# Segment mean of a graph kernel: three 16-bit parts per feature and one 16-bit one-hot per node block, in place of two fp32r parts and a pair of fp32r one-hots

## The chip, the cores and the metric

The kernel runs on one core of one Trainium2 chip. The metric is device microseconds of that core, the median of several executions. Traces come from one profiled execution each. In the text PE is TensorE, DVE is VectorE, ACT is ScalarE, POOL is GpSimd and SP is SyncE. Each engine has an instruction queue that also executes register operations, branches and loads of table words; the profile calls that queue PEldq, DVEq, ACTq.

## The reference

There are 3125 nodes with 16 features and 100000 edges, sorted by their destination `dst` (dense at low numbers, thin at high ones). Four layers follow each other, each with a residual and a layer norm. The change lies in the first one, a mean of the edges' features over the edges that end in a node:

```
dst = edge_index[1]
sums = segment_sum(edge_attr, dst, num_segments=nb_node)
counts = segment_sum(ones, dst, num_segments=nb_node)
denom = where(counts > 0, counts, 1)
x = layernorm(x + sums / denom[:, None])
```

The other three layers (an edge-conditioned convolution in two passes, a second edge network, and two graph convolutions) stay as they are.

## The kernel before

The edges are padded to 98 supertiles of 1024 edges (8 tiles `t` of 128 edges on the partitions), taken as 49 pairs. The nodes are 25 blocks of 128. A segment sum is a product: a one-hot matrix (128 edges by the 128 nodes of a block) is the stationary operand, the edges' values are the moving one, and the sums of all blocks collect in PSUM, 64 columns for each block `c` (`psf[:, c*64 ...]`). Since `dst` is sorted, a supertile touches one or two blocks. Setup works out a table of first block, last block and running count, `win` by supertile and `win2` by pair; `load_window` (L258) loads a word of it into registers on each engine, and a loop over the blocks (`Fori(lo, hi)`) has register bounds.

Each feature is kept exact to fp32 by splitting it: ACT copies the fp32 features (`ea16`) to fp32r (`vals`, high part, L431), POOL subtracts that from the original for the low part (L360), and a column of ones between them counts the edges: 34 columns. SP loads `ea16` (L295), two supertiles ahead. Four supertiles of `vals` are in flight.

DVE makes the one-hots: in `pair_onehots` (loop L876), for each block that a *pair* touches, one fp32r one-hot of 1024 elements for each of the pair's two supertiles (L881), into two fixed buffers `oh_r[:, h]`. PE, in `pair_windows` (loop L506), waits for each and issues 8 matmuls on it (L512), 16 for a block. The word of the next pair is loaded by L258; the outer loop closes at L558, the wait for the low parts is L553, and a small matmul on zeros (L555) hands the pair's `vals` back. Semaphores `oh_ready` and `oh_used` count by block, so that DVE may be one block ahead of PE.

The semaphore chain at the end of the stage: PE's last matmul (L562), then a chain of DVE instructions on the 25 blocks (L941 to L951: counts, means, sum of the parts, residual, layer norm), and the store of the node table, which the gathers of the next layer wait for.

The queues matter below: which register operations stand before which instruction. In the stage before, stationary and moving operands of the matmuls have fixed addresses, and the output address is the same for all 16 matmuls of a block.

Of the kernel before, what the change touches and what calls it, by code (L numbers as in the profile page):

```python
# [5 lines left out]
ALU = mybir.AluOpType  # L6
# [9 lines left out]
P = 128  # L16
N = 3125
E = 100000
D = 16
# [17 lines left out]
WPAIR = [[6, 6], [2, 6]]  # L37
EH = 64
MP = [2 * (MF + 1), 2 * D]
QUADS = PAIRS // 2  # L40
# [17 lines left out]
def build(nc, a):  # L58
    with ExitStack() as ctx:
        def sb(name, shape, dt=F32):  # L60
            return ctx.enter_context(nc.sbuf_tensor(name, shape, dt))

        def sem(name):
            return ctx.enter_context(nc.semaphore(name))
# [3 lines left out]
        with nc.sbuf_tensor("big", [P, 2, T, NH * MP[0]], F32R) as big, nc.sbuf_tensor("oh5", [P, 2, T, CW], F32R) as oh5:  # L68
# [4 lines left out]
            .rearrange("p b (t n) -> p b t n", t=T)  # L73
        sb("rest", [P, 2 * T * (NH * MP[0] + CW) - NC * SUP - T * GW])
        dst_i = sb("dst_i", [P, NSUP, T], I32)
# [33 lines left out]

        ea16 = sb("ea16", [P, 2, T, D])  # L110
        vals = sb("vals", [P, 4, T, 2 * (D + 1)], F32R)
        oh_r = oh5[:, 1, :, :].rearrange("p t n -> p (t n)")[:, 0:2 * SUP]\
# [89 lines left out]

        oh_ready = [[sem(f"oh_ready{p}_{h}") for h in range(2)] for p in range(4)]
        oh_used = [[sem(f"oh_used{p}_{h}") for h in range(2)] for p in range(4)]
        row_used = [sem(f"row_used{p}") for p in range(4)]
        ea_in = [sem(f"ea_in{b}") for b in range(2)]
        ea_cp = sem("ea_cp")
        ea_lo = sem("ea_lo")
# [56 lines left out]
        def _(sp):  # L265
# [25 lines left out]

            with sp.Fori(0, PAIRS) as i:
                for b in range(2):
                    sp.wait_ge(ea_lo, i * 2 + b + 1)
                    sp.dma_start(ea16[:, b, :, :].rearrange("p t f -> p (t f)"),  # L295
                                 e16[bass.ds(i * 2 + b, 1), :, :].rearrange("o p f -> p (o f)")).then_inc(ea_in[b], 16)

# [51 lines left out]
        def _(pool):  # L349
# [5 lines left out]

            pool.sem_inc(ea_lo, 2)

            def split_low(s, b, n):
                pool.wait_ge(ea_cp, s + 1)
                nc.gpsimd.tensor_tensor(vals[:, n, :, D + 1:2 * D + 1], ea16[:, b, :, :],  # L360
                                        vals[:, n, :, 0:D].bitcast(F32), ALU.subtract).then_inc(ea_lo, 1)

            with pool.Fori(0, QUADS) as i:
                for n in range(4):
                    split_low(i * 4 + n, n % 2, n)
            for n in range(2):
                split_low(NSUP - 2 + n, n, n)

# [44 lines left out]
        def _(act):  # L413
# [13 lines left out]
            root(rn_root, rn[:, :, :].rearrange("p s t -> p (s t)"))  # L427
            def split_high(s, b, n, seen):
                act.wait_ge(ea_in[b], seen * 16)
                act.wait_ge(row_used[0], s + 1)  # L430
                nc.scalar.activation(vals[:, n, :, 0:D], ea16[:, b, :, :], ACT.Copy).then_inc(ea_cp, 1)  # L431

            with act.Fori(0, QUADS) as i:
                for n in range(4):
                    split_high(i * 4 + n, n % 2, n, i * 2 + n // 2 + 1)
            for n in range(2):
                split_high(NSUP - 2 + n, n, n, PAIRS)
            act.wait_ge(s_par, 16 * 23)
# [60 lines left out]
        def _(pe):  # L499
# [44 lines left out]
            pe.sem_inc(row_used[0], 4)  # L544
            pe.sem_inc(row_used[1], 2)
# [3 lines left out]
            for bk in range(4):  # L549
                zero_bank(bk)  # L550
            def mean_step(j, k):
                pe.wait_ge(ea_cp, j * 2 + 2)
                pe.wait_ge(ea_lo, j * 2 + 4)  # L553
                pair_windows(0, j, lambda b, t: vals[:, 2 * k + b, t, :], lambda c: psf[:, bass.ds(c * 64, 2 * (D + 1))])
                nc.tensor.matmul(ps[:, 6, 0:32], zeros[:, 0:P], zeros[:, 0:32], start=True, stop=True)\  # L555
                    .then_inc(row_used[0], 2)

            with pe.Fori(0, QUADS) as i:  # L558
                for k in range(2):
                    mean_step(i * 2 + k, k)  # L560
            mean_step(PAIRS - 1, 0)
# [190 lines left out]
        def _(dve):  # L752
# [24 lines left out]
            link(V.memset(ones[:, :], 1.0))  # L777
            link(V.memset(vals[:, :, :, D:D + 1].bitcast(F32), 1.0))
            link(V.memset(vals[:, :, :, 2 * D + 1:2 * D + 2].bitcast(F32), 0.0))
            link(V.memset(parts[0][:, :, :, MF:MF + 1].bitcast(F32), 1.0))  # L780
# [40 lines left out]
            for w in range(4):  # L821
                for h in range(2):
                    dve.sem_inc(oh_ready[w][h], BIAS)
            link(V.memset(sv[:, :], 1.0))
            V.memset(sm[:, :], 0.0).then_inc(s_setup, 1)
# [58 lines left out]

            with dve.Fori(0, PAIRS) as i:
                pair_onehots(0, i)

# [64 lines left out]
            dve.sem_inc(s_node, 1)  # L952

            for l in range(2):
                p = l
# [387 lines left out]
```

## Time and profile before

| | |
|---|---|
| median of 3 runs | 4364.35 us (4363.77 to 4371.9) |
| profiled execution, its own time | 4369.29 us |
| its span, first to last instruction | 4367.5 us |
| segment-mean stage, first to last matmul | 73.0 to 336.4 us |
| one-hots of the stage (DVE) | 146 of 1024 elements |
| matmuls of the stage (PE) | 1168 of 34 columns |
| mean granted TensorE clock | 0.906 |

The rest of the span, from 336.4 us on, is the work of the layers that the diff leaves alone, apart from two short DVE instructions. A row of a source line lists each kind of instruction of that line with its count, the minimum, median and maximum of its duration in ns, and the first and last start in us. The durations do not hold the time between an instruction's end and the next one's start in its queue.

### The profile page before, as it was taken

The numbers are of one execution on the slowest core, as the hardware profiler recorded it, in microseconds if no ns is written. First come the engines' busy times: TensorE is split into PE (matmuls) and PEld (weight loads), VectorE is DVE, ScalarE is ACT, GpSimd is POOL, SyncE is SP. The second block draws the span as 40 slices with busy tenths as digits, with TensorE's granted clock in tenths as the row PEclk, the third lists the DMA queues.
The fourth block names the chain that finished last, engine by engine and source line by source line (L and its number), as shares of the span: only waits on it lengthen the run. The fifth ranks groups of instructions, "written<-read, shape, count | busy, mean of one in ns | idle before, by whom it ended". The sixth has DMA issues, their size and how long they took to land.

```text
span 4367.5 us, 92806 instructions
## 1 busy us (share of the span) xinstructions
PE 3568.2 (82%) x27877; PEld 3016.5 (69%) x27878; DVE 3444.2 (79%) x6087; ACT 2056.7 (47%) x2171; POOL 2951.8 (68%) x2849
## 2 busy tenths in 40 slices
PE   3997999999999699999999957777766666666665
PEld 3995888888888477777777757777755555555554
DVE  7667999999999688888888878888756777566676
ACT  0106999999999599999999900000000000000000
POOL 1325777777777477777777657766437777477776
PEclk9999999999999799999999977777668888688887
DMA  4002111111111321111111111111011111111111
GB/s 51 26 19 24 24 24 24 24 24 24 24 24 23 23 29 31 30 31 30 31 30 31 23 29 30 28 27 25 13 22 34 33 33 33 23 34 33 33 33 24
DMA packets 260307, 121.63 MB, mean 28 GB/s; under 512 B 165614, under 2 KB 222450, under 8 KB 260278
## 3 DMA queue, kind: packets, MB, share of 16 engines
q1 hardware_dynamic: 172470, 90.58, 8.5%
q0 software_dynamic: 87808, 30.68, 7.0%
q8 instruction: 16, 0.26, 0.0%
q14 instruction: 13, 0.11, 0.0%
HBM read 119.25 MB, written 1.78 MB: 28 GB/s over the span
## 4 chain that ended last, share of the span: by engine, by line
PE 31%; POOL 30%; issue 21%; DVE 11%; DVEq 2%; DMA 1%; ACT 1%; SPq 1%; POOLq 0%; ACTq 0%
POOL gb L384 15%; POOL gb L374 15%; PE ps L581 9%; PE ps L597 9%; PE ps L512 7%; PE ps L587 2%; DVE oht L1139 2%; DVE oh L881 1%; ACT v L490 1%; DVE xt L970 1%; PE ps L528 1%; DMA gb<-table,idx 1%; PE ps L703 1%; DVE gb L1174 1%; DVE v L1153 1%
## 5 line engine op out<-in xcount | busy, mean ns | idle before, releaser
L384 POOL DMA_INDIRECT gb<-table,idx x1568 | 1615.6, 1030 | 554.6 <-issue 418.1
L374 POOL DMA_INDIRECT gb<-table,idx x1176 | 1256.4, 1068 | 592.1 <-issue 354.0
L581 PE MATMUL ps<-big,oh 128*128 128x290 f32 (+1 forms) x7840 | 1263.5, 308 | 1.6 <-DVE big L1010 1.6
L581 PEld LDWEIGHTS ps<-big,oh 128*128 128x128 f32 x7840 | 1068.9, 190 | 124.7 <-DVE big L1010 2.2
L597 PE MATMUL ps<-w,ht 128*128 128x320 f32 x3136 | 1008.3, 444 | 95.5 <-DVE xt L970 93.9
L451 ACT ACTIVATE oh<-iota_f,src_n 128x640 fp32r<-128x640 f32 x1372 | 1024.7, 815 | 0.0
L454 ACT ACTIVATE oh<-oh,ones 128x2560 fp32r<-128x2560 f32 (+1 forms) x392 | 849.4, 2167 | 12.7
L597 PEld LDWEIGHTS ps<-w,ht 128*128 128x128 f32 x3136 | 557.3, 191 | 356.7 <-DVE xt L970 165.4
L970 DVE TENSOR_TENSOR xt<-ps,gb 128x640 f32<-128x640 f32 x784 | 642.5, 820 | 90.7 <-PE ps L597 25.6
L703 PE MATMUL ps<-tabb,oht 128*128 128x240 bf16 x3920 | 527.7, 294 | 110.2 <-DVE mk L1209 98.2
L978 DVE TENSOR_REDUCE msg<-xt 128x80 f32<-128x1280 f32 (+1 forms) x392 | 580.4, 1481 | 0.0
L495 ACT ACTIVATE hh<-t 128x400 f32<-128x400 f32 x2 | 1.1, 536 | 1160.5 <-DVE t L1263 1160.5
L869 DVE TENSOR_TENSOR oh_b<-dst_f,iota_f 128x512 bf16 (+1 forms) x488 | 316.5, 689 | 271.0 <-PE ps L737 229.4
L703 PEld LDWEIGHTS ps<-tabb,oht 128*128 128x128 bf16 x3920 | 400.1, 108 | 184.1 <-DVE mk L1209 123.7
L881 DVE TENSOR_TENSOR oh<-dst_f,iota_f 128x1024 fp32r (+1 forms) x292 | 351.4, 1224 | 139.4 <-PE ps L512 100.6
L1010 DVE TENSOR_TENSOR big<-parts,oh_h 128x1160 fp32r<-128x1160 f32 (+1 forms) x392 | 426.2, 1087 | 0.2
L650 PE MATMUL ps<-tabb,oht 128*128 128x80 bf16 x5880 | 299.1, 231 | 66.0 <-DVE mk L1168 63.0
L650 PEld LDWEIGHTS ps<-tabb,oht 128*128 128x128 bf16 x5880 | 292.7, 120 | 71.7 <-DVE mk L1168 67.8
L1139 DVE TENSOR_SCALAR oht<-eat,pid_c 128x1024 bf16<-128x1024 f16 x735 | 327.6, 490 | 18.0 <-DMA eat<-vtab 16.9
L490 ACT ACTIVATE v<-v 128x384 fp32r<-128x384 f32 x98 | 51.2, 523 | 566.2 <-DVE v L1154 460.9
L1209 DVE TENSOR_TENSOR mk<-ps,oh_h 128x480 bf16<-128x480 f32 x392 | 255.2, 651 | 54.8 <-PE ps L703 53.9
L512 PE MATMUL ps<-vals,oh 128*128 128x34 f32 x1168 | 258.8, 376 | 27.4 <-DVE oh L881 23.9
(212 smaller groups left out, 2576.5 us busy)
## 6 DMA issues: line engine op xcount, KB each, us to landing
gb<-table,idx POOLq DMA_INDIRECT x2744, 2.3
eat<-in_eat SPq DMA_DIRECT2D x196, 192.0 KB, 2.4
eat<-vtab SPq DMA_DIRECT2D x147, 256.0 KB
ea<-in_edge_attr SPq DMA_DIRECT2D x98, 64.0 KB, 1.8
idx<-in_dst SPq DMA_DIRECT2D x196, 4.0 KB, 1.5
idx<-in_src SPq DMA_DIRECT2D x147, 4.0 KB, 1.5
ea<-in_edge_attr SPq DMA_DIRECT2D x1, 784.0 KB, 19.4
table<-tabb SPq DMA_DIRECT2D x2, 300.0 KB, 4.4
```

Source lines behind the costliest of these rows:

```text
L374: nc.gpsimd.indirect_dma_start(out=gb[:, b, t, 0:tabw[p]], out_offset=None, in_=tabs[p], in_offset=bass.IndirectOffsetOnAxis(ap=idx[:, b, ...
L384: nc.gpsimd.indirect_dma_start(out=gb[:, b, t, 0:tabw[p]], out_offset=None, in_=tabs[p], in_offset=bass.IndirectOffsetOnAxis(ap=idx[:, b, ...
L451: nc.scalar.activation(oh5[:, b, t, :], iota_f[:, 0:CW], ACT.Abs, bias=src_n[:, bass.ds(s, 1), t]).then_inc(a_abs[l], 1)
L454: nc.scalar.activation(oh5[:, b, t0:t1, :], oh5[:, b, t0:t1, :].bitcast(F32), ACT.Relu, bias=ones[:, 0:1], scale=-1.0).then_inc(a_done[l], 1)
L512: mm = nc.tensor.matmul(out, oh_r[:, h, t, :], rhs_of(h, t), start=False, stop=False, skip_group_check=True)
L581: mm = nc.tensor.matmul(out, oh5[:, b, t, c * P:(c + 1) * P], big[:, b, t, 0:W], start=False, stop=False, skip_group_check=True)
L597: mm = nc.tensor.matmul(ps[:, WPAIR[l][t // 2 % 2] + c, 0:MJ * D], ht[:, b, (t // 2) * P:(t // 2 + 1) * P], w2[l][:, c, :], start=True, st ...
L650: mm = nc.tensor.matmul(ps[:, 5 + g, u * AW:(u + 1) * AW], oht[:, k, c, e:e + P], tabk[:, c, part, :, :], start=(c + part == 0), stop=(c = ...
L703: mm = nc.tensor.matmul(ps[:, 5 + g % 3, u * GW:(u + 1) * GW], oht[:, k, c, e:e + P], tabc[:, c, :, :], start=(c == 0), stop=(c == NC - 1) ...
L970: V.tensor_tensor(pv, wv, repeat(xin, 2, J_), ALU.mult).then_inc(p_done[l], 1)
L978: V.tensor_reduce(msg[:, b, 4 * h:4 * h + 4, 0:J_], pv, AX.X, ALU.add).then_inc(r_done[l], 1)
L1010: V.tensor_tensor(big[:, b, 4 * h:4 * h + 4, 0:NH * MP[l]].rearrange("p t (h f) -> p t h f", h=NH), repeat(parts[l][:, b, 4 * h:4 * h + 4, ...
```

## The change

It replaces pairs by supertiles in the stage's one-hots, and fp32r by bf16:

- DVE loops over 98 supertiles with the table `win`. For each block of a supertile it makes one bf16 one-hot of 1024 elements, into slot `turn = (off + c) & 3` of a ring of four (`oh_f`). To compare in 16 bits, the node numbers are held as fp16 less 1600 (`iota_h`, `MID`), and `dst_f` is lowered by `MID` for the stage and raised again after it.
- Each feature is split in three bf16 parts: high (ACT), rest = original less high (POOL, in place in `ea16`, fp32), mid = bf16 of the rest (ACT), low = rest less mid (POOL). With the ones column that is 49 columns. ACT and POOL take a pair (256 elements) in one instruction, and four pairs are in flight, with four `ea16` buffers and four loads under way.
- PE loads the words of both supertiles of a pair, waits for the pair's low parts, and for each supertile and block issues 8 matmuls whose stationary operand lies in the ring slot `turn`.
- The closing chain on DVE has one more addition (the third part).

```
-            def mean_step(j, k):
-                pe.wait_ge(ea_cp, j * 2 + 2)
-                pe.wait_ge(ea_lo, j * 2 + 4)
-                pair_windows(0, j, lambda b, t: vals[:, 2 * k + b, t, :], lambda c: psf[:, bass.ds(c * 64, 2 * (D + 1))])
+            def mean_step(j, r):
+                bounds = [load_window(pe, j * 2 + b) for b in range(2)]
+                pe.wait_ge(ea_lo, j + (R + 1))
+                for b in range(2):
+                    lo, hi, off = bounds[b]
+                    with pe.Fori(lo, hi) as c:
+                        turn = pe.snap((off + c) & (R - 1), min_val=0, max_val=R - 1)
+                        pe.wait_ge(om_ready, off + c + 1)
+                        for t in range(T):
+                            mm = nc.tensor.matmul(psf[:, bass.ds(c * 64, 3 * D + 1)],
+                                                  oh_f[:, bass.ds(turn, 1), t, :].rearrange("p o n -> p (o n)"),
+                                                  vals[:, r, b, t, 0:3 * D + 1], start=False, stop=False, skip_group_check=True)
+                        mm.then_inc(om_used, 1)
...
-            with dve.Fori(0, PAIRS) as i:
-                pair_onehots(0, i)
+            with dve.Fori(0, NSUP) as s:
+                lo, hi, off = load_window(dve, s)
+                with dve.Fori(lo, hi) as c:
+                    turn = dve.snap((off + c) & (R - 1), min_val=0, max_val=R - 1)
+                    dve.wait_ge(om_used, off + c + 1)
+                    oh = oh_f[:, bass.ds(turn, 1), :, :].rearrange("p o t n -> p (o t) n")
+                    V.tensor_tensor(oh, bc(one_sup(dst_f, s), P), repeat(iota_h[:, bass.ds(c * P, P)], 1, T),
+                                    ALU.is_equal).then_inc(om_ready, 1)
...
+            link(V.tensor_scalar(iota_h[:, :], iota_f[:, :], -float(MID), None, ALU.add))
...
+            link(V.tensor_scalar(dst_f[:, :, :], dst_f[:, :, :], -float(MID), None, ALU.add))
...
+            def rest_of(j, r):
+                pool.wait_ge(ea_hi, j + 1)
+                nc.gpsimd.tensor_tensor(ea16[:, r, :, :, :], ea16[:, r, :, :, :], vals[:, r, :, :, 0:D],
+                                        ALU.subtract).then_inc(ea_rest, 1)
+            def low_part(j, r):
+                pool.wait_ge(ea_mid, j + 1)
+                nc.gpsimd.tensor_tensor(vals[:, r, :, :, 2 * D + 1:3 * D + 1], ea16[:, r, :, :, :],
+                                        vals[:, r, :, :, D + 1:2 * D + 1], ALU.subtract).then_inc(ea_lo, 1)
...
+            link(V.tensor_tensor(t1[:, :, 0:D], t1[:, :, 0:D], a0[:, :, 2 * D + 1:3 * D + 1], ALU.add))
```

## Rows read from the trace of the kernel before

**Rows 1.** The page: the span.

```profile
span 4367.5 us, 92806 instructions
```

**Rows 2.** Busy time by engine in the stage (count), clock, DMA.

```profile
70.00:336.00 266.00, 259.45 (x1215) 256.52 (x1215) 178.82 (x146) 26.74 (x94) 73.92 (x94) 1.00 0.08 23
```

**Rows 3.** Timeline of one block: start, length, instruction, idle before and its releaser.

```profile
76.54 3.59 PE L512 MATMUL ps<-vals,oh 128*128 128x34 f32 x16
76.78 1.23 DVE L881 TENSOR_TENSOR oh<-dst_f,iota_f 128x1024 fp32r x1 [0.39 <-PE ps L512]
...
79.97 0.21 PE L555 MATMUL ps<-zeros 128*128 128x32 bf16 x1
...
80.36 3.49 PEld L512 LDWEIGHTS ps<-vals,oh 128*128 128x128 f32 x16 [0.28 <-issue]
```

**Rows 4.** Line 512 (matmuls of a block), from 73 to 336 us.

```profile
L512 PE MATMUL ps<-vals,oh x1167: 375/375/393, 73.0 to 335.9; 128*128 128x34 f32 x195
L512 PEldq FUSED_REGOPS  x72: 46/51/51, 76.4 to 332.8; - x72
```

**Rows 5.** Lines 258, 506, 558 and 512, PE's queue, one turn (78 to 80.3 us).

```profile
L258 PEldq FUSED_REGOPS  x2: 42/105/168, 79.1 to 79.5; - x2
L258 PEldq TENSOR_LOAD <-win x1: 306/306/306, 79.2 to 79.2; - x1
L258 PEldq SEQ_ASSERT  x1: 18/18/18, 79.7 to 79.7; - x1
...
L506 PEldq FUSED_REGOPS  x2: 68/110/152, 78.1 to 80.0; - x2
L506 PEldq ALU_OP  x2: 32/34/36, 78.2 to 79.8; - x2
L506 PEldq COMPARE_BRANCH  x1: 67/67/67, 78.3 to 78.3; - x1
L506 PEldq MOVE  x1: 29/29/29, 79.9 to 79.9; - x1
...
L558 PEldq COMPARE_BRANCH  x1: 234/234/234, 78.5 to 78.5; - x1
...
L512 PEldq FUSED_REGOPS  x1: 51/51/51, 80.3 to 80.3; - x1
```

**Rows 6.** Line 737 (bf16 matmuls of both graph convolutions) and one block of it.

```profile
L737 PE MATMUL ps<-gb,oh_b x1024: 182/183/223, 3236.5 to 4348.0; 128*128 128x48 bf16 x171
L737 PEldq FUSED_REGOPS  x244: 161/173/173, 3236.2 to 4349.3; - x122
...
3236.49 0.48 PE L737 MATMUL ps<-gb,oh_b 128*128 128x48 bf16 x8 [3.08 <-issue]
```

**Rows 7.** Lines 451 (ACT) and 1153 (DVE): operands at a register plus a constant.

```profile
L451 ACT ACTIVATE oh<-iota_f,src_n x1372: 806/815/822, 355.4 to 2502.7; 128x640 fp32r<-128x640 f32 x196
L451 ACTq FUSED_REGOPS  x1316: 37/46/57, 384.5 to 2480.8; - x188
...
L1153 DVE TENSOR_TENSOR v<-gb,ea x196: 277/285/304, 2548.9 to 3144.1; 128x128 f32<-128x128 f32 x196
L1153 DVEq FUSED_REGOPS  x192: 57/60/64, 2548.7 to 3130.6; - x192
```

**Rows 8.** DVE's one-hots (line 881), and line 258 in its queue, 70 to 73.2 us.

```profile
L881 DVE TENSOR_TENSOR oh<-dst_f,iota_f x146: 1217/1226/1228, 71.6 to 333.2; 128x1024 fp32r x146
...
L258 DVEq TENSOR_LOAD <-win x2: 316/440/565, 70.1 to 72.5; - x2
```

**Rows 9.** The splits: line 360 on POOL (128 elements), line 431 on ACT.

```profile
L360 POOL TENSOR_TENSOR vals<-ea,vals x98: 428/437/1214, 53.5 to 324.1; 128x128 fp32r<-128x128 f32 x98
...
L431 ACT ACTIVATE vals<-ea x98: 294/312/315, 53.1 to 322.8; 128x128 fp32r<-128x128 f32 x98
```

**Rows 10.** Timeline of setup and of the closing chain on DVE.

```profile
6.73 1.83 DVE L789 CAST iota_f<-xt 128x3200 f32<-128x3200 int32 x1
...
38.04 0.69 DVE L838 CAST ht<-acc 98x1024 f32<-98x1024 int32 x1 [9.11 <-DMA acc<-in_src_row]
...
339.94 0.57 DVE L947 TENSOR_TENSOR t<-t,ps 128x400 f32<-128x400 f32 x1
```

More of the change, by code:

```diff
@@ L38 @@
 EH = 64
+MID = NP_ // 2
+R = 4
 MP = [2 * (MF + 1), 2 * D]
@@ L73, in build @@
             .rearrange("p b (t n) -> p b t n", t=T)
-        sb("rest", [P, 2 * T * (NH * MP[0] + CW) - NC * SUP - T * GW])
+        rest = sb("rest", [P, 2 * T * (NH * MP[0] + CW) - NC * SUP - T * GW])
+        iota_h = rest[:, 0:NP_ // 2].bitcast(F16)
+        REST0 = NP_ // 2 + R * SUP // 2
+        VW = R * 2 * T * (3 * D + 2) // 2
+        vals = rest[:, REST0:REST0 + VW].bitcast(BF16).rearrange("p (r b t f) -> p r b t f", r=R, b=2, t=T)
+        ea16 = rest[:, REST0 + VW:REST0 + VW + R * 2 * T * D].rearrange("p (r b t f) -> p r b t f", r=R, b=2, t=T)
+        oh_f = rest[:, NP_ // 2:NP_ // 2 + R * SUP // 2].bitcast(BF16).rearrange("p (r t n) -> p r t n", r=R, t=T)
         dst_i = sb("dst_i", [P, NSUP, T], I32)
@@ L108, in build @@
         neg_dst = rn
-        ea16 = sb("ea16", [P, 2, T, D])
-        vals = sb("vals", [P, 4, T, 2 * (D + 1)], F32R)
         oh_r = oh5[:, 1, :, :].rearrange("p t n -> p (t n)")[:, 0:2 * SUP]\
@@ L203, in build @@
         oh_ready = [[sem(f"oh_ready{p}_{h}") for h in range(2)] for p in range(4)]
+        om_ready = sem("om_ready")
+        om_used = sem("om_used")
         oh_used = [[sem(f"oh_used{p}_{h}") for h in range(2)] for p in range(4)]
         row_used = [sem(f"row_used{p}") for p in range(4)]
-        ea_in = [sem(f"ea_in{b}") for b in range(2)]
-        ea_cp = sem("ea_cp")
+        ea_in = [sem(f"ea_in{r}") for r in range(R)]
+        ea_hi = sem("ea_hi")
+        ea_rest = sem("ea_rest")
+        ea_mid = sem("ea_mid")
         ea_lo = sem("ea_lo")
@@ L289, in _, with load_pair @@
             sp.dma_start(vtab, row_v).then_inc(s_vtab, 16)
-            with sp.Fori(0, PAIRS) as i:
+            def load_pair(i, r):
+                sp.wait_ge(ea_lo, i * R + r + 1)
                 for b in range(2):
-                    sp.wait_ge(ea_lo, i * 2 + b + 1)
-                    sp.dma_start(ea16[:, b, :, :].rearrange("p t f -> p (t f)"),
-                                 e16[bass.ds(i * 2 + b, 1), :, :].rearrange("o p f -> p (o f)")).then_inc(ea_in[b], 16)
+                    sp.dma_start(ea16[:, r, b, :, :].rearrange("p t f -> p (t f)"),
+                                 e16[bass.ds(i * 2 * R + 2 * r + b, 1), :, :].rearrange("o p f -> p (o f)")).then_inc(ea_in[r], 16)
+            with sp.Fori(0, PAIRS // R) as i:
+                for r in range(R):
+                    load_pair(i, r)
+            load_pair(PAIRS // R, 0)
             def store_table(p):
@@ L354, in _ @@
                                            ext[:, :, :].rearrange("p a s -> p (a s)"), P, RMAX).then_inc(s_extp, 1)
[L356 to L367, printed above, removed]
+            pool.sem_inc(ea_lo, R)
+            def rest_of(j, r):
[6 more added lines that the diff above has]
+                                        vals[:, r, :, :, D + 1:2 * D + 1], ALU.subtract).then_inc(ea_lo, 1)
+            rest_of(0, 0)
+            with pool.Fori(0, PAIRS // R) as i:
+                for r in range(R):
+                    rest_of(i * R + (r + 1), (r + 1) % R)
+                    low_part(i * R + r, r)
+            low_part(PAIRS - 1, 0)
             def gather(p, b, seen):
@@ L427, in _, with high_part, mid_part @@
             root(rn_root, rn[:, :, :].rearrange("p s t -> p (s t)"))
[L428 to L437, printed above, removed]
+            def high_part(j, r, seen):
+                act.wait_ge(ea_in[r], seen * 32)
+                act.wait_ge(row_used[0], j + 1)
+                nc.scalar.activation(vals[:, r, :, :, 0:D], ea16[:, r, :, :, :], ACT.Copy).then_inc(ea_hi, 1)
+            def mid_part(j, r):
+                act.wait_ge(ea_rest, j + 1)
+                nc.scalar.activation(vals[:, r, :, :, D + 1:2 * D + 1], ea16[:, r, :, :, :], ACT.Copy).then_inc(ea_mid, 1)
+            high_part(0, 0, 1)
+            with act.Fori(0, PAIRS // R) as i:
+                for r in range(R):
+                    high_part(i * R + (r + 1), (r + 1) % R, i + (1 if r + 1 < R else 2))
+                    mid_part(i * R + r, r)
+            mid_part(PAIRS - 1, 0)
             act.wait_ge(s_par, 16 * 23)
@@ L543, in _ @@
                     pe.sem_inc(oh_used[w][h], BIAS + 1)
-            pe.sem_inc(row_used[0], 4)
+            pe.sem_inc(row_used[0], R)
+            pe.sem_inc(om_used, BIAS + R)
             pe.sem_inc(row_used[1], 2)
@@ L550, in _ @@
                 zero_bank(bk)
-            def mean_step(j, k):
-                pe.wait_ge(ea_cp, j * 2 + 2)
-                pe.wait_ge(ea_lo, j * 2 + 4)
-                pair_windows(0, j, lambda b, t: vals[:, 2 * k + b, t, :], lambda c: psf[:, bass.ds(c * 64, 2 * (D + 1))])
+            def mean_step(j, r):
[4 more added lines that the diff above has]
+                    with pe.Fori(lo, hi) as c:
+                        c = nc.s_assert_within(c, 0, NB - 1, skip_runtime_bounds_check_because="a block index out of the window table")
+                        turn = pe.snap((off + c) & (R - 1), min_val=0, max_val=R - 1)
[5 more added lines that the diff above has]
+                        mm.then_inc(om_used, 1)
                 nc.tensor.matmul(ps[:, 6, 0:32], zeros[:, 0:P], zeros[:, 0:32], start=True, stop=True)\
[L556 to L560, printed above, removed]
+                    .then_inc(row_used[0], 1)
+            with pe.Fori(0, PAIRS // R) as i:
+                for r in range(R):
+                    mean_step(i * R + r, r)
             mean_step(PAIRS - 1, 0)
@@ L777, in _ @@
             link(V.memset(ones[:, :], 1.0))
-            link(V.memset(vals[:, :, :, D:D + 1].bitcast(F32), 1.0))
-            link(V.memset(vals[:, :, :, 2 * D + 1:2 * D + 2].bitcast(F32), 0.0))
+            link(V.memset(vals[:, :, :, :, D:D + 1], 1.0))
             link(V.memset(parts[0][:, :, :, MF:MF + 1].bitcast(F32), 1.0))
@@ L823, in _ @@
                     dve.sem_inc(oh_ready[w][h], BIAS)
+            dve.sem_inc(om_ready, BIAS)
             link(V.memset(sv[:, :], 1.0))
@@ L882, in pair_onehots @@
                                         ALU.is_equal).then_inc(oh_ready[w][h], 1)
-            with dve.Fori(0, PAIRS) as i:
-                pair_onehots(0, i)
+            with dve.Fori(0, NSUP) as s:
+                lo, hi, off = load_window(dve, s)
+                with dve.Fori(lo, hi) as c:
+                    c = nc.s_assert_within(c, 0, NB - 1, skip_runtime_bounds_check_because="a block index out of the window table")
+                    turn = dve.snap((off + c) & (R - 1), min_val=0, max_val=R - 1)
[3 more added lines that the diff above has]
+                                    ALU.is_equal).then_inc(om_ready, 1)
             def layer_norm(xx):
@@ L952, in _ @@
             dve.sem_inc(s_node, 1)
+            link(V.tensor_scalar(dst_f[:, :, :], dst_f[:, :, :], float(MID), None, ALU.add))
             for l in range(2):
```

## The prediction

> **What bounds the kernel now.** I read the span first [rows 1], then the busy time by stage, because the diff touches one stage and the page's shares are means over all. In that stage PE is busy 259 of 266 us and DVE 179 [rows 2], so PE sets it. The timeline of one block shows how: 16 matmuls in 3.59 us, during which DVE makes two one-hots of 1.23 us and stands waiting for PE before each [rows 3]. The matmuls start 0.213 us apart (3.59 less one duration of 0.375, over 15) [rows 3, 4]. There are 1168 of them in 73 blocks of 16, and 49 pairs take 336.4 − 73.0 = 263.4 us, or 5.38 us a pair. That is the number to beat. POOL and ACT are busy 74 and 27 us there and are no bound.
>
> The granted clock printed for the stage is 1.00 [rows 2]. I use no clock in the sum, only durations from rows.
>
> One thing does not show in the busy shares: the queue work of PE. In rows 5 the reader sees the register operations, the table load and the branches between two blocks. They run while the matmuls of the block before still wait in the queue, so they cost only 0.28 us of PE's idle time where a pair ends [rows 3]. They are covered by 16 slow matmuls. The change shortens this cover.
>
> **What a queue instruction costs.** From the first register operation of line 258 (79.1 us) to the weight load that follows the whole chain (80.36 us) lie eight queue instructions: 42, 306, 168, 18, 36, 29, 152 and 51 ns, together 0.80 us [rows 3, 5]. The other 0.46 us are the gaps behind them, 0.06 us each. So a queue instruction costs its duration plus 0.06 us.
>
> **The matmuls themselves.** A supertile touches 122 blocks in total (line 737 goes through the same table twice and has 244 block turns [rows 6]). So 122 × 8 = 976 bf16 matmuls of 49 columns replace 1168. Eight of 48 columns took 0.48 us in one block, start to end [rows 6]; all 122 blocks are 59 us at most, against 258 now. If this were all, PE would drop out as the bound.
>
> **The addresses.** The stationary operand now lies at register `turn` times a stride plus a constant that differs for each `t`. How many register operations does that cost? Two places in the trace have operands like this. On line 451 ACT reads a column at `s` plus a constant `t`: 1372 instructions, 1316 register operations [rows 7]. The 56 without one are the four steps outside the loop, in two passes of seven (4 × 7 × 2 = 56), where `s` is a constant. On DVE, line 1153 gives 192 operations for 196 instructions, again all but the four in the step outside the loop [rows 7]. So each distinct constant costs an operation of its own; where 16 matmuls share one address, as now, there is one for the block (72 for 1167 matmuls [rows 4]). For the change I count eight for each block, one ahead of each weight load. Its result is the operand of that load, so the load can't be queued ahead of it. At 0.051 + 0.06 = 0.111 us each [rows 5], and 0.01 us for handing over the load and the matmul, that is c = 0.12 us a matmul, more than twice the pace of the matmuls.
>
> **PE's queue for one pair.** Two window loads: 2 × (0.042 + 0.306 + 0.168 + 0.018 + 4 × 0.06) = 1.55. The wait for the low parts, one ALU operation: 0.10. Two set-ups of the block loop: 2 × (0.036 + 0.029 + 0.152 + 3 × 0.06) = 0.79. For each block the turn and the wait (I take the 0.173 that line 737 pays for its wait and address [rows 6]) and the loop's end, 0.173 + 0.06 + 0.068 + 0.032 + 0.067 + 3 × 0.06 = 0.58; there are 122/49 = 2.49 blocks in a pair: 1.44. The outer loop's end, now once in four pairs: (0.234 + about 0.1 + 3 × 0.06)/4 = 0.13. Together 4.0 us. The matmuls: 2.49 × 8 × 0.12 = 2.4. Sum 6.4 us a pair, 314 us for 49. Almost nothing of it is covered, since the array finishes its matmul before the next arrives. Against 263.4 the stage grows by 51 us.
>
> **DVE's one-hots.** 122 of 1.23 us [rows 8] are 150 us instead of 179; the output is bf16, but `dst_f` is still fp32, and line 1153's fp32 shows no faster rate per element (0.285 us for 128, with a fixed part), so I keep 1.23. Its queue needs a table load for each supertile. Two loads in a row lie 70.1 and 72.5 us, 2.4 us apart, one of them 0.25 us longer than the other [rows 8], so a turn without waits is about 2.15 us: 98 × 2.15 = 211, plus 24 second blocks at 0.65 (register work alone) to 1.23 us: 226 to 240 us. That is 4.6 to 4.9 us a pair, less than PE's 6.4, so the ring of four stays full and DVE waits for PE.
>
> **The splits.** ACT: 98 copies of 256 elements, each under 2 × 0.312 [rows 9], at most 61 us. POOL: 98 subtractions of 256 elements. One of 128 takes 0.437 us, or up to 1.214 when it meets a one-hot [rows 9]; doubled, 0.87, and with a one-hot of 1.23 in front 2.1 us, so at most 4.2 us a pair, below 6.4. Four pairs in flight cover the latency. Loads: four at once instead of two, the same bytes.
>
> The row on POOL shows that the two engines exclude each other: 1.214 is what is left of a one-hot that started 0.3 us before, plus about 0.3. The Trainium skill ("SBUF — State Buffer", Who interferes with whom) says that a DVE instruction with two SBUF inputs and a GpSimd instruction that reads SBUF hold a shared port in turn, each for its whole length. By that rule alone the stage would be 122 × 1.23 + 98 × 0.87 = 235 us; the trace agrees with it in kind.
>
> **Setup and end.** `iota_h` costs up to the 1.83 us of the same 3200 elements [rows 10], the lowering of `dst_f` some 0.6 us; the 9.11 us in which DVE waits for the `src_row` load hide them. Without that cover they would cost 2.4 us. The third addition at the end is on the path: 0.57 plus a link, 0.6 us [rows 10]. The raising of `dst_f` comes after the table is handed out and hides behind the store and the first gathers.
>
> **Sum.** 4369.3 (the profiled execution's own time) + 51 + 0.6 = 4421. The median of the runs stands 4.9 us below the profiled one: 4416 us, 1.2% slower.
>
> **Rivals.** *The addresses are free.* If one register operation for a block serves all eight loads, PE's queue needs 4.0 + 0.2 us a pair, about 206 us, and DVE's queue sets the stage at 226 us (or the shared port at 235). The end moves by 226 − 263 + 0.6 = −37 us: 4327 us. For it speaks that no row shows a matmul with such an address, and that matmuls of line 737 with a register in the output run eight in 0.48 us. Against it speak both rows 7; there the output address is one and the same for the eight. The Trainium skill ("TensorE: Matmul & The Clock Gate", Back-to-back issue gap) gives small matmuls a floor of about 25 ns from start to start; by it the 976 would be 24 us and this rival would hold. The price at which it turns: 4.0 + 19.9 c = 5.38 gives c = 0.069 us a matmul. Below that the change is faster. Chance 0.15.
>
> *It comes out even.* c near 0.069, if a register operation costs much less between matmuls than in a chain of its kind, 0.065 to 0.078: 4364 us, within 0.2%. Chance 0.04.
>
> *A dearer queue.* If queue and array don't overlap at all, c rises by the 0.04 us of a matmul's pace to 0.16: 7.2 us a pair, 353 us, +90 us: 4454 us. Chance 0.11.
>
> **How the numbers follow.** My case has 0.70: 4416 us, with c from 0.09 to 0.145, which gives 5.8 to 6.9 us a pair, +21 to +75 us, 4385 to 4440 us. The range reaches over the even case and the dearer queue, 4352 to 4455, and leaves out the free addresses and a little at the top. A measurement of this kernel tells a change from none at about 0.2%, 9 us. Faster 0.15, within 0.2% 0.04, slower 0.81.
>
> **What would show it.** Right: the stage's matmuls end near 387 us; line by line, PE's queue holds about 976 register operations at the new matmul line, the matmuls of a block start 0.11 to 0.13 us apart, PE is busy less than half of the stage's time, and DVE waits for PE ahead of its one-hots. Wrong: about 122 or 244 register operations there, matmuls 0.03 to 0.05 us apart, the stage over by about 300 us, and PE waiting for DVE. POOL waits that reach PE would point to the shared port. A stage after 390 us that changes its length would be something that I have not counted.

## The result and the profile after

The changed kernel takes 4433.36 us, the median of four runs (4429.8 to 4436.92), against 4365.78 us of four runs of the kernel before on the same chip: a ratio of 1.0152, 95% interval 1.0135 to 1.017. It is 1.5% slower. The forecast was 4416 us and slower, with a range of 4352 to 4455. The direction and the range hold; the time is 17 us above.

The page of the profiled execution begins with its span, 67.6 us longer than before [rows 1]:

```profile
span 4435.1 us, 94383 instructions
```

The store of the first node table is issued where the stage's closing chain ends. Its row in the timeline stands at 347.65 us before and here:

```profile
415.58 0.38 SPq L316 DMA_DIRECT2D table<-tab  x1
```

That is 67.9 us later, so the stage holds the whole difference and nothing behind it gives any back. This one time is the measure of the stage in all that follows ("the store").

The busy times of the stage, in the columns of [rows 2], and in a second row the 68 us that the stage has gained:

```profile
70.00:336.00 266.00, 116.14 (x808) 84.02 (x808) 121.87 (x100) 29.36 (x78) 72.97 (x78) 1.00 0.07 19
336.00:404.00 68.00, 31.09 (x218) 22.58 (x218) 28.20 (x24) 4.96 (x13) 12.09 (x13) 1.00 0.02 6
```

PE was busy 259 of 266 us; in the same window it is now busy 44% of the time, and DVE, the busiest, 46%. Nothing looks like a bound. It shows only in the view of one line with its queue's instructions. The matmul line, which answers to [rows 4], and who waits for whom:

```profile
L588 PEldq FUSED_REGOPS  x976: 46/46/88, 73.3 to 403.2; - x196
L588 PEld LDWEIGHTS ps<-rest x976: 102/104/105, 73.6 to 403.3; 128*128 x196
L588 PE MATMUL ps<-rest x976: 200/220/221, 73.6 to 403.3; 128*128 128x49 bf16 x196
L588 PEldq ALU_OP  x244: 32/36/36, 73.3 to 402.3; - x122
its engine sat idle before it (us, times) until:
  issue: 280.8, 199
  DVE rest L931: 96.6, 34
  POOL rest L380: 33.5, 13
```

There are 976 register operations for 976 matmuls, where there had been 72 for 1167. The idle time in front of the loads ends mostly in "issue" (211 of the 236 us of the loads alone), which is the queue itself. And the one-hots, which answer to [rows 8], of 1.225 us as before, wait for PE 112 times of 122:

```profile
L931 DVE TENSOR_TENSOR rest<-dst_f,rest x122: 1224/1225/1508, 72.0 to 394.4; - x122
its engine sat idle before it (us, times) until:
  PE ps L588: 166.7, 112
  issue: 8.9, 10
```

The timeline of three blocks and of the small matmul that closes a pair, for [rows 3]:

```profile
198.21 1.13 PE L588 MATMUL ps<-rest 128*128 128x49 bf16 x8 [2.63 <-POOL rest L380]
200.25 1.12 PE L588 MATMUL ps<-rest 128*128 128x49 bf16 x8 [0.91 <-issue]
201.52 0.20 PE L592 MATMUL ps<-zeros 128*128 128x32 bf16 x1
203.95 1.13 PE L588 MATMUL ps<-rest 128*128 128x49 bf16 x8 [2.23 <-DVE rest L931]
```

Eight matmuls take 1.13 us, and one of them 0.22, so they start (1.13 − 0.22)/7 = 0.130 us apart. From a pair to the next lie 3.7 us (200.25 to 203.95). The waits named there, for DVE and for POOL, are misleading: DVE itself waits for PE, and the second experiment below takes POOL away without an effect. "Ended last" among several signals is all that such a name says.

### The profile page after: what moved, and what is told of

Its sections match the earlier page's. It is cut to its first block, busy times and chain, and to the rows that moved or that the text cites. A ratio compares the mean times of both kernels' runs of the same rounds, so it can differ in the third digit from the quotient of the medians.

```text
span 4435.1 us, 94383 instructions
## 1 busy us (share of the span) xinstructions
PE 3449.8 (78%) x27685; PEld 2863.6 (65%) x27686; DVE 3418.2 (77%) x6066; ACT 2065.9 (47%) x2171; POOL 2963.8 (67%) x2849
## 4 chain that ended last, share of the span: by engine, by line
POOL 29%; PE 27%; issue 23%; DVE 12%; DVEq 3%; DMA 2%; ACT 1%; SPq 1%; POOLq 0%; ACTq 0%
POOL gb L405 15%; POOL gb L395 14%; PE ps L618 9%; PE ps L634 9%; PE ps L588 2%; DVE oht L1187 2%; PE ps L624 2%; DVE oh L920 1%; PE ps L538 1%; DVE xt L1018 1%; ACT v L516 1%; DVE rest L931 1%; DVEq L268 1%; DMA gb<-table,idx 1%; PE ps L740 1%
## 5 line engine op out<-in xcount | busy, mean ns | idle before, releaser
L1187 DVE TENSOR_SCALAR oht<-eat,pid_c 128x1024 bf16<-128x1024 f16 x735 | 326.2, 489 | 19.5 <-DMA eat<-vtab 18.2
L588 PE MATMUL ps<-rest 128*128 128x49 bf16 x976 | 137.3, 218 | 199.8 <-DVE rest L931 96.6
L931 DVE TENSOR_TENSOR rest<-dst_f,rest x122 | 150.0, 1229 | 175.6 <-PE ps L588 166.7
```

Of the source, the lines that this page charges most:

```text
L1187: V.tensor_scalar(oht[:, k, c, :], vb[:, k, :], pid_c[:, c:c + 1], None, ALU.is_equal).then_inc(oht_done[p], 1)
```

## The experiments

Nine kernels ran besides the changed one. "Store" is the row of the timeline quoted above in each one's profile; the difference is to the 347.65 us of before. Where a ratio stands, it is against runs of the kernel before on the same chip (medians 4366 to 4372 us); the other rows have a single execution.

| kernel | store, us | to before | time, us | ratio, 95% interval |
|---|---|---|---|---|
| changed | 415.58 | +67.9 | 4433.36 | 1.0152 (1.0135 to 1.0170) |
| e1_fixed_slots | 337.19 | −10.5 | 4363.05 | 0.9994 (0.9984 to 1.0003) |
| e8_after_no_pool | 414.13 | +66.5 | 4433.96 | one execution |
| e12_after_dst_pairs | 413.84 | +66.2 | 4439.29 | one execution |
| e2_before_reg_moving | 398.89 | +51.2 | 4422.4 | 1.0126 (1.0109 to 1.0142) |
| e13_reg_first_only | 366.47 | +18.8 | 4385.54 | one execution |
| e6_pairs_bf16 | 294.55 | −53.1 | 4314.94 | 0.9878 (0.9862 to 0.9895) |
| e7_pairs_no_pool | 269.13 | −78.5 | 4291.3 | one execution |
| e9_dst_pairs | 244.62 | −103.0 | 4267.11 | 0.9767 (0.9751 to 0.9784) |
| e11_slots_dst_pairs | 324.83 | −22.8 | 4348.39 | 0.9948 (0.9931 to 0.9964) |

**Is it the register address?** e1_fixed_slots is the changed kernel, with the ring's slot fixed by the supertile (its number modulo four), so that the stationary operand's address is a constant. Everything else stays: 122 blocks, 976 matmuls, two window loads a pair, three parts.

```
-                        turn = pe.snap((off + c) & (R - 1), min_val=0, max_val=R - 1)
...
-                                                  oh_f[:, bass.ds(turn, 1), t, :].rearrange("p o n -> p (o n)"),
+                                                  oh_f[:, 2 * (r & 1) + b, t, :],
```

> The changed kernel, but the ring slot follows the supertile (s & 3) instead of the block count, so that the stationary operand's address is a constant; DVE pays for it with one more register operation and, for a second block of a supertile, a wait for PE's last block. Everything else is as in the changed kernel. My theory (eight register operations for each block on PE's queue set the pace): the register operations at the matmuls fall from 976 to about 122, a block's eight matmuls follow each other in 0.2 to 0.35 us instead of 0.98, a pair falls from 6.7 to 4.6 to 4.9 us on both queues, the stage from 330 to 225 to 240 us, the run to 4325 to 4345 us, faster than both kernels. Rival 1 (DVE's load of a table word for each supertile sets the pace): stage stays near 330 us, 4433 us. Rival 2 (the shared SBUF port of POOL and DVE sets it): the same 330 us.

Measured: the store falls by 78.4 us against the changed kernel, and the run by about 70. One line of its profile, the matmul line, to be laid beside the one above:

```profile
L587 PE MATMUL ps<-rest x976: 216/219/222, 73.4 to 325.2; 128*128 128x49 bf16 x196
L587 PEldq FUSED_REGOPS  x122: 46/46/52, 73.3 to 324.8; - x122
```

There is one register operation for a block, for the output's address, and eight matmuls take 0.51 us instead of 1.13:

```profile
111.98 0.51 PE L587 MATMUL ps<-rest 128*128 128x49 bf16 x8 [1.55 <-DVE rest L929]
112.39 0.20 PE L591 MATMUL ps<-zeros 128*128 128x32 bf16 x1
114.60 0.51 PE L587 MATMUL ps<-rest 128*128 128x49 bf16 x8 [2.00 <-DVE rest L929]
```

So they start (0.51 − 0.22)/7 = 0.04 us apart, and from the last block of a pair to the next pair lie 2.6 us (111.98 to 114.60) instead of 3.7. The price of the register address is shown: 122 × (1.13 − 0.51) = 76 of the 78 us.

The stage was expected at 225 to 240 us and took 252. DVE's queue sets it now. It loads one table word for each supertile, and these loads keep one distance from the first of them on, when no slot has to be waited for yet:

```profile
L268 DVEq TENSOR_LOAD <-win x15: 301/306/564, 70.3 to 97.2; - x15
```

That is 1.92 us a turn. Over the whole stage the 73 turns with one block take 1.83 to 2.18 us, 139 us together, and the 24 turns with two blocks 4.3 to 5.2 us, 112 us together. In these the second block waits until PE has freed the slot that it shares with the first (the profile counts 35 waits of DVE for PE, 43.5 us). The run gained 5 us of the stage's 10.5 against before: from the first store to that of the next layer lie 7.7 us more in this profile, and in e11_slots_dst_pairs, with the same loops, 2.4 us. Why stays open.

**Is it GpSimd or the shared port?** e8_after_no_pool is the changed kernel with POOL's two subtractions replaced by bare increments of the semaphores.

```
-                nc.gpsimd.tensor_tensor(ea16[:, r, :, :, :], ea16[:, r, :, :, :], vals[:, r, :, :, 0:D],
-                                        ALU.subtract).then_inc(ea_rest, 1)
+                pool.sem_inc(ea_rest, 1)
```

> The changed kernel without POOL's 98 subtractions: only the semaphores are raised, so the rest and the low part are left out of the sums (high and a copy of the whole take their place). My theory: POOL is not on the path, stage 325 to 330 us, the run within 5 us of the changed kernel. Rival (the shared port): the stage falls by up to 98 x 0.66 = 65 us.

Measured: store at 414.13 us, 1.5 us earlier, and the run at 4433.96. POOL is not on the path, though the changed kernel's rows name it 13 times as the one waited for.

**Is it the compare?** e12_after_dst_pairs is the changed kernel with the destination numbers in 16 bits as well, each stored twice (the edit is shown with e9_dst_pairs below).

> The changed kernel with only the compare altered: destination numbers in 16 bits and stored twice, so that the one-hot takes about 0.67 us instead of 1.22; the slot of the ring stays a register's value. Theory A, TensorE's queue (eight register operations a block) is the bound and VectorE's compare lies in its shadow: the stage stays at 326 to 331 us and the run at 4427 to 4437 us. Theory B, the compare or its wait is part of the turn (the first of a supertile's blocks waits for it): the stage shortens by up to 122 x 0.55 = 67 us, the run to 4365 to 4400 us.

Measured: the one-hots fall from 1.225 to 0.70 us on average, the store by 1.7 us. DVE's work lies wholly in the shadow of PE's queue; its wait for PE grows from 166.7 to 227.0 us:

```profile
L919 DVE TENSOR_TENSOR rest<-rest x122 | 85.4, 700 | 238.6 <-PE ps L590 227.0 <-issue 11.6
```

The one execution took 4439.29 us, beside runs of before of 4372.23 in the median on that chip: no gain either.

**Does it hold for the slow matmuls of the kernel before?** e2_before_reg_moving puts the same kind of address, a register plus a constant for each `t`, on the moving operand of the kernel before. Its matmuls start 0.213 us apart, so an operation of 0.11 to 0.13 us should hide.

```
+                        at = pe.snap(((off >> 12) + 2 * k + h) & 3, min_val=0, max_val=3) if w == 0 else None
...
-                            mm = nc.tensor.matmul(out, oh_r[:, h, t, :], rhs_of(h, t),
+                            mm = nc.tensor.matmul(out, oh_r[:, h, t, :], rhs_of(h, t) if w else vals[:, bass.ds(at, 1), t, :].rearrange("p o n -> p (o n)"),
```

> The kernel before, with one edit: in the segment mean the moving operand's slot is held in a register (its value is always that of the constant it replaces), so that each of the 1168 matmuls gets a register operation ahead of it. My theory (queue work costs only what the array doesn't cover): PE's queue needs 5.9 us a pair against the array's 5.4, so the stage grows from 263 to 280 to 295 us, the run to 4380 to 4400 us. Rival (each register operation adds its 0.12 us to the stage wherever it stands): 1168 x 0.12 = 140 us more, 4505 us. Rival (they are all covered): 4365 us.

Measured: +51.2 us at the store, the stage 314 us where 280 to 295 were expected, the run 4422 us where 4380 to 4400 were; the expectation was too low.

```profile
120.45 0.11 PEld L556 LDWEIGHTS ps<-zeros 128*128 128x128 bf16 x1
...
121.91 3.49 PEld L513 LDWEIGHTS ps<-vals,oh 128*128 128x128 f32 x16 [1.35 <-issue]
121.92 3.60 PE L513 MATMUL ps<-vals,oh 128*128 x16 [1.25 <-issue]
```

The block's 16 matmuls take 3.60 us as before, so within a block the operation does hide. What grew is the gap in front of the block, from 0.28 [rows 3] to 1.35 us. Over all 48 steps from a pair to the next, the time between two weight loads beyond the usual 0.213 us grew from 0.29 to 1.23 us on average. The queue no longer runs ahead through a block: its instructions between two pairs, which had run under the block before, now come after it. That can have two causes, since the edit also put 257 ALU operations for slots and waits on the line, where there had been none, and moved the wait for a block's second one-hot from the weight load onto one of them (the wait for the first stood on a register operation before, too).

e13_reg_first_only tells them apart: only the first matmul of a half block has the register address, so the waits and the slot's calculation stay in the queue, but 146 operations are left of 1168.

```
-                            mm = nc.tensor.matmul(out, oh_r[:, h, t, :], rhs_of(h, t) if w else vals[:, bass.ds(at, 1), t, :].rearrange("p o n -> p (o n)"),
+                            mm = nc.tensor.matmul(out, oh_r[:, h, t, :], rhs_of(h, t) if w or t else vals[:, bass.ds(at, 1), t, :].rearrange("p o n -> p (o n)"),
```

> The run e2_before_reg_moving cost 51 us although the 16 matmuls of a block took no longer; only the gaps in front of the blocks grew. It changed two things: a register operation ahead of each of the 16 matmuls, and the wait for a one-hot, which now stands on a register operation in the queue and no longer on the weight load. This kernel leaves the second and takes away most of the first: only the first of a half block's eight matmuls has its slot in a register, the other seven a constant. Theory A, the wait in the queue is what holds it up (nothing behind it can be prepared while it waits): the store of the table stays near 398.9 us, at 385 to 400, and the run at 4408 to 4424 us. Theory B, the operations between the matmuls do (each must be issued after the load before it was handed over, so the queue is at the block's end only when the array is): the queue runs ahead by up to seven matmuls again, the store lies at 348 to 365 us and the run at 4366 to 4385 us.

Measured: the store at 366.47 us, 1.5 us beyond the end of theory B's range (the run, 4385.54, is 0.5 us beyond), and far from theory A's. The gap in front of the blocks is short again:

```profile
123.53 0.11 PEld L556 LDWEIGHTS ps<-zeros 128*128 128x128 bf16 x1
124.16 3.49 PEld L513 LDWEIGHTS ps<-vals,oh 128*128 128x128 f32 x16 [0.53 <-issue]
```

So of the 51 us, 32 (398.9 − 366.5) hang on the operations between the matmuls, which don't cost a block any time themselves and yet keep the queue at the array's pace; 19 are left for the wait in the queue and the slot's own calculation. The gaps add up to the same: between two pairs they are 0.29 us before, 0.56 here and 1.23 in e2_before_reg_moving, between two blocks of one pair 0.14, 0.39 and 0.39. That makes 48 × 0.67 = 32 us for the operations and 48 × 0.27 + 24 × 0.25 = 19 us for the rest.

**What are the change's other parts worth?** e6_pairs_bf16 keeps the three bf16 parts, the 16-bit node numbers and the four pairs in flight, and takes back the ring and the windows by supertile: it uses before's pair loop with two fixed one-hot buffers, 146 one-hots and 1168 matmuls.

```
+                pair_windows(0, j, lambda b, t: vals[:, r, b, t, 0:3 * D + 1], lambda c: psf[:, bass.ds(c * 64, 3 * D + 1)],
+                             lambda h, t: oh_f[:, h, t, :])
...
+            with dve.Fori(0, PAIRS) as i:
+                pair_onehots(0, i, oh_f, iota_h)
```

> The changed kernel's three bf16 parts, 16-bit comparison and four pairs in flight, but the kernel before's loop: one-hots by pair and block into two fixed buffers, 146 one-hots and 1168 matmuls, now bf16. My theory: with fixed addresses PE's queue needs under 3 us a pair, and DVE is the bound: 146 x 1.23 = 180 us if POOL fits in the gaps, the stage 180 to 190 us, the run about 4290 us. If DVE's one-hots and POOL's 98 subtractions of 0.66 us exclude each other one for one, 245 us, about 4350 us. Rival (bf16 matmuls or the three parts are what made the change slow): the stage at 300 us or more.

Measured: 4314.94 us, 1.2% faster than before, the store 53 us earlier. The stage took 209.6 us, between the expectation's two cases (180 to 190 us if POOL fits in the gaps, 245 if the two engines exclude each other). There are 20% more one-hots and matmuls than in the changed kernel, and the store comes 121 us earlier. The groups by cost (busy and mean, then the idle time in front):

```profile
L910 DVE TENSOR_TENSOR rest<-dst_f,rest 128x1024 bf16 x146 | 200.1, 1435 | 12.3 <-PE ps L538 9.7 <-issue 2.6
L538 PE MATMUL ps<-rest 128*128 128x49 bf16 x1168 | 73.6, 219 | 156.5 <-DVE rest L910 138.7 <-POOL rest L380 9.6 <-issue 8.1
L375 POOL TENSOR_TENSOR rest<-rest 128x256 f32<-128x256 f32 x45 | 72.8, 1619 | 68.4 <-ACT rest L452 68.4
L380 POOL TENSOR_TENSOR rest<-rest 128x256 bf16<-128x256 f32 x46 | 71.0, 1544 | 0.0
```

Now DVE is the bound, busy 200 of 209 us, and its one-hots are longer than anywhere before, 1.435 us.

**Why 1.435?** e7_pairs_no_pool is e6_pairs_bf16 with e8's edit on POOL.

> The pair loop with bf16 parts (the run of the kernel e6_pairs_bf16), but GpSimd's two subtractions a pair are left out: it only raises the semaphores, so the middle and low parts of the output are wrong and the time of the stage alone is read. In e6 VectorE's one-hots took 1.435 us on average and GpSimd's subtractions 1.54 to 1.62 us, where the changed kernel had 1.22 and 0.66 for most of them. Theory A, the two engines stand in each other's way at SBUF: the 146 one-hots fall back to 1.22 to 1.24 us each, which is 146 x 0.2 = 29 us less, and the stage takes 180 to 187 us instead of 209.6; the run comes to about 4288 us. Theory B, the one-hot is longer in e6 for another reason (its own address, TensorE reading the buffer): they stay at 1.43 us and the stage at 205 to 212 us.

Measured: the stage 25 us shorter, the one-hots at 1.222 us.

```profile
L909 DVE TENSOR_TENSOR rest<-dst_f,rest 128x1024 bf16 x146 | 171.1, 1222 | 15.8 <-PE ps L536 9.3 <-issue 5.8
```

Where the one-hots stand in line, POOL's subtractions cost them 0.21 us each, and are themselves stretched. (The expectation read 0.66 us for most subtractions of the changed kernel. Only its second one took that: 0.69 us on average, and 1.54 in e6_pairs_bf16. Its first one already took 1.23, and 1.62 in e6_pairs_bf16.) Theory A held. The Trainium skill ("SBUF — State Buffer", Who interferes with whom) says that a DVE instruction with two SBUF inputs and a GpSimd instruction that reads SBUF contend; the trace agrees. In the changed kernel the same contention, 1.23 us for the first subtraction, cost the stage at most the 1.5 us of e8_after_no_pool.

**Why did the 16-bit node numbers not speed up the compare?** e9_dst_pairs is e6_pairs_bf16 with the destination in fp16 too, each number stored twice side by side, so that neighbouring elements of all three operands lie next to each other.

```
+            link(V.tensor_copy(dst_2, repeat(dst_f[:, :, :], 3, 2)))
...
+                cols = repeat(iota_h[:, bass.ds(c * P, P)].rearrange("p (n c) -> p n c", c=2), 1, T)
+                pairs = repeat(dst_2[:, bass.ds(j * 2 + h, 1), :, :].rearrange("p o t c -> p (o t) c"), 2, P // 2)
+                return V.tensor_tensor(oh_f[:, h, :, :].rearrange("p t (n c) -> p t n c", c=2), pairs, cols,
+                                       ALU.is_equal)
```

> e6 with one more thing: the destination numbers of the compare are in 16 bits too, each stored twice side by side, so that all three operands of the one-hot's compare are 16-bit and have neighbouring elements. The changed kernel made only the node numbers and the result 16-bit; its compare still read the destination as a 32-bit value repeated along the columns, and took 1.22 us for 1024 columns, as the before kernel's 32-bit one did. Theory A: the compare goes at twice the rate only if all its operands are 16-bit, so each takes 0.6 to 0.75 us; VectorE is no longer the bound, the stage is set by the queue of TensorE or by GpSimd's two subtractions a pair (about 1.6 us each under contention, 3.2 us a pair), and takes 150 to 180 us instead of 209.6; the run comes to 4255 to 4290 us. Theory B: the rate does not depend on this, the compare stays at 1.22 us or above, the stage at 205 to 215 us and the run at 4310 to 4320 us.

Measured: 4267.11 us, 2.3% faster than before and the fastest of all. The line of the one-hots, minimum, median and maximum in ns:

```profile
L909 DVE TENSOR_TENSOR rest<-rest x145: 676/693/1182, 72.4 to 231.6; 128x1024 bf16 x145
its engine sat idle before it (us, times) until:
  PE ps L540: 43.1, 51
  issue: 4.5, 13
```

0.69 us instead of 1.22: theory A. (0.69 is the median; with POOL's subtractions in between the mean is 0.81.) The Trainium skill ("VectorE: DVE Perf Modes", What auto-detection actually checks) says that the faster mode of a two-source operation is taken if every tensor is 16-bit with a step of 1 or −1. This pair of kernels agrees: with `dst_f` in fp32 and repeated along the columns the compare took 1.22 us with or without 16-bit node numbers. The earlier compare missed both conditions, the type and the step; whether one of them alone would have kept it slow was not tried. Nor was it tried what sets the 160 us of this stage.

**Windows by supertile or by pair?** e11_slots_dst_pairs puts the same compare into e1_fixed_slots.

> The ring of four with fixed slots (the run of the kernel e1_fixed_slots) and the destination numbers in 16 bits, each stored twice side by side, as in e9_dst_pairs, where the one-hot took 0.67 us instead of 1.22. This tells whether the windows by supertile (122 one-hots, 98 window loads on each queue) are worth more than the windows by pair (146 one-hots, 49 window loads). Theory A, the queues bound it now: in e1 the turn of VectorE's queue was 1.84 us a supertile outside its one-hots' own time or more, so a supertile with 1.25 one-hots of 0.67 us still takes 1.45 to 1.65 us, 142 to 162 us in all, no shorter than e9's 159 us by more than its noise of a few us; the run comes to 4255 to 4275 us. Theory B, VectorE's compare was what bound e1: the stage falls by 122 x 0.55 = 67 us from 252, to 185 us, and the run stays at 4290 to 4300 us.

Both theories missed by their numbers: 4348.39 us, the store only 12.4 us earlier than e1's. DVE is busy 89.9 us in a stage of 240:

```profile
L918 DVE TENSOR_TENSOR rest<-rest 128x1024 bf16 (+1 forms) x122 | 89.9, 737 | 152.5 <-PE ps L589 119.3 <-issue 33.2
```

For the most part the name PE in this row misleads, as above. The starts of PE's blocks, read from the timelines and sorted by what lies between two of them (mean us between starts, and how often):

```
                             changed   e1      e11
second block of a supertile  1.97      2.07    1.61   x24
second supertile of a pair   2.03      1.50    1.48   x49
next pair                    3.70      2.59    2.59   x36
next pair, past the outer    4.07      2.94    2.94   x12
```

The last two rows are the same in e1 and e11, though the compare takes 1.23 us and more in the one and 0.69 in the other: this step is PE's queue, with its two window loads and loop set-ups. But behind it PE waits for DVE at the second supertile, so the pair as a whole goes at the pace of DVE's queue:

```profile
L270 DVEq TENSOR_LOAD <-win x11: 302/305/322, 76.4 to 96.5; - x11
```

That is 2.01 us for a supertile in e11, with a compare of 0.69, where e1 took 1.92 with one of 1.23. Over the stage 73 turns with one block make 145 us (139 in e1), and the 24 with two blocks 95 us (112 in e1). So the faster compare helped only where two blocks follow each other, 18 us, and 6 of these were lost in the other turns. Theory A had the right bound, the queues, with two sizes wrong: the turn of a supertile with one block, and the second block, which waits for PE.

The windows by pair, with one load and one set-up, need about 160/49 = 3.3 us for a whole pair, the windows by supertile 240/49 = 4.9. Saving 24 one-hots and 192 matmuls of 0.04 us is not worth a second window load on each queue. The shared slot has its part in this difference, and was not tried apart.

## Why the prediction was right, and where it was short

**What bounds the kernel before** and **the one-hots' price**: 1.23 us was kept, measured 1.225. Right, and e9_dst_pairs shows what it hung on.

**One register operation for each matmul.** Eight a block were expected, from two lines on other engines; 976 were found. e1_fixed_slots shows that this is what the change costs: 78 us of the stage. The rival of the free addresses had put 37 us below before; with fixed addresses the store in fact came 10.5 us earlier. DVE's queue sets the stage there, as the rival had it, and a supertile with one block takes it 1.91 us, less than the 2.15 of the sum; but one with two blocks takes 4.69 instead of 2.8 to 3.4, since in e1_fixed_slots its second block waits for the slot. The even rival and the dearer queue (c = 0.16) did not occur.

**PE is the bound and everything else is covered.** Shown for POOL by e8 (1.5 us) and for DVE by e12 (1.7 us). The turn of DVE's queue, put at 2.15 us, is 2.03 in the changed kernel while it doesn't wait. A subtraction of 256 elements on POOL, put at 0.87 us, takes 0.66 alone. Neither mattered. PE was to be busy less than half of the stage, and was, at 44%.

**Setup and end.** The first matmul starts at 73.59 us, 0.57 later than before; in the other kernels it starts between 72.7 and 73.5, so setup shows nothing beyond its scatter. The added addition took 0.57 us and its link 0.03, as counted.

**The mis-sized terms.** The pair was put at 6.4 us and 49 of them at 314; measured, the stage goes from 73.59 to 403.55, 330.0 us or 6.73 a pair (its end had been forecast near 387). The step that was short is "PE's queue for one pair", in two terms:

- c, taken as 0.12 us, measured 0.130: 976 × 0.010 = 9.8 us.
- A supertile's second block, put at 0.58 + 8 × 0.12 = 1.54 us, took 1.97. Less the 0.08 of the term above, 24 × 0.35 = 8.4 us are left. The 0.58 went by short instructions: the branch at the loop's end as 0.067 us, which is what it takes when the loop is left. The 24 times that it is taken it costs 0.217 or 0.224, and a longer register operation of 0.137 us follows:

```profile
L583 PEldq COMPARE_BRANCH  x122: 67/67/224, 74.7 to 403.6; - x122
...
L583 PEldq FUSED_REGOPS  x1: 137/137/137, 129.6 to 129.6; - x1
```

The other transitions came out as summed: the next pair 0.58 + 0.96 + 0.39 + 1.65 = 3.58, measured 3.70 (of which 0.08 are c), and past the outer loop 4.10, measured 4.07. The two terms make 18.2 us; the stage is 16 us and the run 17 us above the forecast, so the other terms together were about 2 us too high.

## What to carry to other kernels

Before a tile's slot is put in a register, count the operands with different constant offsets behind that register: each costs the engine's queue an operation, 0.13 us a matmul here, and even where the operations hide under slower matmuls they end the queue's run ahead. Unroll to fixed slots, or let two fixed buffers do. Then add up the next queue: here a table word and a loop set-up for each supertile cost DVE's queue 1.9 to 2.0 us, whether the compare inside took 1.23 or 0.69. When an operand is narrowed to gain rate, look at every operand of the instruction, its element step too: here the half of the step left the compare at 1.22 us, and the whole of it gained 48 us.

## What was unexpected of the hardware

**The queue's run ahead is worth more than the operations in it.** In e2_before_reg_moving a block's 16 matmuls took 3.60 us with the register operations and 3.59 without [rows 3], and the kernel still lost 51 us, 32 of them to these operations (e13_reg_first_only).

**The granted clock of the first stage.** The windows print 1.00 for it [rows 2]. But the same kernel's edge stage, later, runs blocks of 16 fp32r matmuls through the same line, and its rows come in two sorts:

```profile
2749.03 1.96 PE L512 MATMUL ps<-v,oh 128*128 128x96 f32 x16 [1.27 <-DVE oh L881]
2751.86 3.62 PE L512 MATMUL ps<-v,oh 128*128 128x96 f32 x16 [0.88 <-DVE oh L881]
```

The windows of these two, with the granted clock before the last two columns:

```profile
2747.50:2751.80 4.30, 1.96 (x16) 1.86 (x16) 0.99 0.25 68
2751.90:2755.30 3.40, 3.40 (x16) 3.40 (x16) 0.50 0.05 5
```

At 2.4 GHz 16 of them take 1.96 us, at 1.2 GHz 3.62. The 16 of the first stage, with a third of the columns, took 3.59 [rows 3], 0.213 us apart, which is the pace of the lower level. The bf16 matmuls say the same of the changed kernel's stage: eight of 48 columns take 0.48 us at a granted 0.50 (3236.49 us, before [rows 6]) and 0.36 at 1.00 (3303.82 us, changed kernel), and the eight of 49 columns in e1_fixed_slots took 0.51. And the trace has no record of the clock there at all: the first one stands at 369.2 us in the kernel before and at 437.9 us in the changed one, behind the stage. So the printed 1.00 is no reading, and by their durations both kernels ran this stage at the lower level; before's PE was as long as it was for its clock. The level itself is argued from the durations, since no record shows it; the forecast used durations alone and does not depend on it.
